# A graph layer's fourth part: additions ahead of the ranks' product, slot comparisons last

**Profile.** The page is one execution under the profiler, slowest core; times in us unless marked ns, Lnnn a source line. Parts: engine busy times, 40 slices in busy tenths (PEclk is TensorE's granted clock), DMA queues, the critical chain, the costliest instruction groups (busy, mean ns, idle before and its releaser), DMA issues. The chain is left out here.

```text
span 2954.7 us, 49074 instructions
## 1 busy us (share of the span) xinstructions
PE 2274.5 (77%) x12451; PEld 1838.3 (62%) x12451; DVE 1919.6 (65%) x4329; ACT 1188.2 (40%) x3509; POOL 1890.8 (64%) x1857
## 2 busy tenths in 40 slices
PE   3767677657988887688888877777777698439997
PEld 2555455446776666467776756666666577329996
DVE  3666666555777676577776655555555499966664
ACT  2666666543444444444444443333233122122221
POOL 1777677777777777777777776555555255542443
PEclk8998989888999999899999988999998899759999
DMA  7899988969999997699998868777777599721222
GB/s 231 251 270 268 270 236 250 242 187 292 308 282 282 280 269 227 197 288 281 285 282 276 264 193 254 232 248 233 231 241 237 176 332 323 272 89 30 43 45 37
DMA packets 306000, 681.89 MB, mean 231 GB/s; under 512 B 45371, under 2 KB 154316, under 8 KB 305562
## 3 DMA queue, kind: packets, MB, share of 16 engines
q1 hardware_dynamic: 171546, 385.89, 45.6%
q0 software_dynamic: 89264, 231.89, 23.4%
q10 hardware_dynamic: 45061, 62.61, 7.5%
HBM read 365.28 MB, written 314.93 MB: 230 GB/s over the span
## 5 line engine op out<-in xcount | busy, mean ns | idle before, releaser
L1092 POOL DMA_INDIRECT space<-msg,put_row x1664 | 1604.9, 964 | 706.9 <-issue 569.7
L964 PE MATMUL agg_ps<-held_rows,hot 128*128 128x256 f32 x2940 | 750.2, 404 | 152.8 <-DVE base L821 152.7
L964 PEld LDWEIGHTS agg_ps<-held_rows,hot 128*128 128x128 f32 x2940 | 564.2, 200 | 246.2 <-issue 138.8
L953 PE MATMUL msg_ps<-window_high,pick 128*128 128x256 f32 x1664 | 520.4, 340 | 214.7 <-ACT msg L1021 115.9
L1021 ACT ACTIVATE msg<-msg_ps,cur 128x256 f32<-128x256 f32 x1664 | 648.5, 476 | 2.9 <-PE msg_ps L954 2.9
L997 ACT ACTIVATE before_sum<-rank_ps,share_bias,share_scale 128x98 bf16<-128x98 f32 x412 | 178.1, 432 | 910.9 <-PE rank_ps L939 900.4
L953 PEld LDWEIGHTS msg_ps<-window_high,pick 128*128 128x128 f32 x1664 | 337.4, 203 | 297.6 <-ACT msg L1021 207.5
L954 PE MATMUL msg_ps<-window_low,pick 128*128 128x256 f32 x1664 | 444.9, 295 | 0.0
L856 DVE TENSOR_TENSOR found<-rank_ps,home 128x392 f32<-128x392 f32 x416 | 234.3, 563 | 213.9 <-ACT before_sum L997 213.0
L954 PEld LDWEIGHTS msg_ps<-window_low,pick 128*128 128x128 f32 x1664 | 339.4, 204 | 6.9
L811 DVE TENSOR_TENSOR hot<-held_rows,known_ps 128x640 f32<-128x640 f32 x294 | 239.9, 816 | 157.7 <-PE agg_ps L964 141.7
(11 more groups left out here) (212 smaller groups left out, 2809.3 us busy)
## 6 DMA issues: line engine op xcount, KB each, us to landing
held_rows<-space SPq DMA_DIRECT2D x294, 642.5 KB
rel<-rel_rows SPq DMA_DIRECT2D x208, 256.0 KB
held_rows<-space SPq DMA_DIRECT2D x65, 514.0 KB, 5.8
window<-h_rows SPq DMA_DIRECT2D x208, 128.0 KB
space<-msg,put_row POOLq DMA_INDIRECT x1664
space<-zero ACTq DMA_DIRECT2D x12, 1542.0 KB
more_rows<-space SPq DMA_DIRECT2D x33, 514.0 KB, 6.1
space<-zero ACTq DMA_DIRECT2D x11, 1349.2 KB, 10.1
```

Of the source, the lines that this page charges most:

```text
L953: t_.matmul(msg_ps[half][:, i, :], lhsT=pick[:, g, e0:e0 + P], rhs=high[:, g, :], start=True, stop=False)
L964: last = t_.matmul(agg_ps[ring % 2][:, 0, :], lhsT=hot[:, ring % 2, m, :], rhs=data[:, m, 0:D], start=(m == 0), stop=(m == MAIN - 1))
L1092: pool.indirect_dma_start(out=space[k % 2], out_offset=bass.IndirectOffsetOnAxis(ap=put_row[:, bt, kk:kk + 1], axis=0), in_=msg[:, bt, kk, ...
```

**Old kernel.**

| what | value |
|---|---|
| median of 3 runs | 2960.45 us |
| profiled execution, its own time | 2956.53 us |
| profiled execution, its span | 2954.7 us |
| mean granted TensorE clock (1 is full speed) | 0.917 |
| PE (TensorE) busy | 2274.5 us, 77% |
| DVE (VectorE) busy | 1919.6 us, 65% |
| ACT (ScalarE) busy | 1188.2 us, 40% |
| POOL (GpSimd) busy | 1890.8 us, 64% |
| DMA traffic | 681.89 MB, mean 231 GB/s |

**Reference program.**

```python
def _L0_gnn_ref(x, W, bias, edge_row, edge_col, edge_val):
    h = x @ W
    msgs = h[edge_col] * edge_val[:, None]
    agg = jax.ops.segment_sum(msgs, edge_row, num_segments=N_NODES)
    return agg + bias
...
x = x + _L0_gnn_ref(_layernorm(x, axis=-1), W, bias, src, dst, edge_weight)
x = x + _L0_ffn_ref(_layernorm(x, axis=-1)[None], ...)[0]   # top half by x @ wr + br
```

**Modification.** The new order of VectorE's work holds in the fourth part alone (`k == PARTS - 1`). There `add_up` of the tiles of two batches ago is called right behind `make_home`, ahead of `place`, and all of a batch's `make_hot` calls come behind `place`. Before, the first `make_hot` stood ahead of `place`, `add_up` inside it between the reduction and the rows of the places, and a second `make_hot` behind it.

```diff
                 todo = items(k, j, q, bt)
-                for item in todo[:1]:
+                ahead = 0 if k == PARTS - 1 else 1
+                for item in todo[:ahead]:
                     make_hot(k, *item)
+                if not ahead:
+                    for item in items_back(k, j, q, bt, 2):
+                        add_up(k, *item)
...
                 def sums():
-                    for item in items_back(k, j, q, bt, 2):
+                    for item in items_back(k, j, q, bt, 2) if ahead else []:
                         add_up(k, *item)
 
                 if not (last and bt == 3):
                     place(q if bt < 3 else q + 1, (bt + 1) % 4, (new_pick, sums))
                 else:
                     sums()
-                for item in todo[1:]:
+                for item in todo[ahead:]:
                     make_hot(k, *item)
```

**Forecast.** TensorE waiting for VectorE's additions was taken to bound the fourth part; a step falls from 27.2 to 21.7 us, near the GpSimd and DMA floors. 5.5 us in 20 steps saves 110 us: 2850 us, range 2822 to 2885.

**Outcome.** Faster: a run takes 4.4% less time than it did.

| what | before | after |
|---|---|---|
| median of 4 runs | 2960.77 us | 2832.93 us (2824.5 to 2835.59) |
| ratio | | 0.9563, 95% interval 0.9541 to 0.9585 |
| span of the profiled execution | 2954.7 us | 2833.8 us |
| PE busy | 2274.5 us, 77% | 2241.6 us, 79% |
| DVE busy | 1919.6 us, 65% | 1920.5 us, 68% |

The kernel is 4.4% faster. Instructions and bytes are the same; VectorE and GpSimd are busy for the same time, and TensorE for 33 us less, though it does the same matmuls.

The account below looks back on a forecast made before the run.

Parts of the forecast that it names:

- The cause: Fourth part: TensorE waits for VectorE's late additions to free its PSUM buffers, 5.96 us of each 27.2 us step.
- The comparisons: Fourth part: slots' comparisons move behind, but their sums come over 2 us later, so they should be in time.
- the floor: Fourth part: with the waits gone, next floors are GpSimd at 20.3 us and DMA near 22; 21.7 us a step taken.
- 27.2 - 6.0 = 21.2 us: Fourth part: the step time if both of TensorE's waits for additions go entirely.
- near 22 us: Fourth part: DMA share 0.79 rising to 0.93 gives 23.1 us a step in the worst stretch, about 22 by lighter ones.
- GpSimd's 16 scatters: Fourth part: 16 scatters of 0.968 us with about 0.3 us between, a close floor of 20.3 us a step.
- The number of steps: Fourth part: 5.5 us saved in each of 20 steps, 110 us in all.
- The feared way: Fourth part: additions wait at a batch's head, late comparisons stall TensorE; about 2965 us. Within 0.2% 0.02, slower 0.03.

**Why the prediction was right, and where its sum was short.**

**The cause held.** In the fourth part TensorE sums tiles of gathered rows into two PSUM buffers, and VectorE must add a buffer's sum to `base` before TensorE may use the buffer again. The forecast was that TensorE waited 5.96 us a step for these additions, since VectorE, which works in program order, first made a comparison that itself waited, then the product with the ranks, the pick and the reduction; early additions would free it. This is the main cause of the measured 4.4%: with the additions alone moved the kernel ran at 0.9585 of before, with the whole change at 0.9563, and the intervals overlap. The trace shows the wait itself go, from 87.6 us in 400 (5.96 us a step) to 3.5 us in 300 (0.24 us a step).

**The comparisons.** The forecast had them in time at their new place. They mostly were: TensorE waited nine times in 300 us, 10.5 us in all, for a comparison, in the slack that it has beside GpSimd. The forecast did not say how the gain divides. With the comparisons alone moved the ratio was 0.9788, half the gain, because VectorE then no longer stands at a comparison before it comes to the addition; with additions in front and the comparison right behind them the ratio was 0.9583. So the second half of the edit is a partial substitute for the first and adds nothing measurable to it. The trace of before has 113 us of waiting for VectorE at the comparison and 87.6 us for TensorE at the addition, and could be read either way; the gain went with the second.

**The step that was short: the floor.** The forecast was 21.7 us a step and 110 us in all; 20.2 us and 128 us were measured (128 us between the medians, 121 us between the two profiled runs). Two terms were mis-sized.

- It said that taking the waits away gives 27.2 - 6.0 = 21.2 us. It left out TensorE's clock. In the timeline of before, 1900 to 2100 us, a tile's ten matmuls took 2.39 us where no wait stood ahead of them, 3.5 to 4.1 us behind each wait of 3.49 us, and 2.40 or 3.98 us behind a wait of 2.35 us. The mean matmul took 433 ns against 387 after the change; fifty of them a step are 2.3 us. Without waits and at full clock TensorE needs 18.9 us: with one scatter a step left out it was busy without a break in the windows from 1900 to 2100 us and did 794 of these matmuls, or 15.9 steps, in 300 us. And 18.9 + 5.96 + 2.3 is 27.2, the whole step of before. The windows of before show the clock (columns: us, PE, PEld, DVE, ACT and POOL busy, granted clock, DMA share, GB/s), and the group by line of the run with one scatter fewer the pace:

```profile
2010.00:2020.00 10.00, 6.51 (x26) 5.37 (x25) 4.59 (x8) 2.09 (x8) 6.18 (x7) 0.83 0.89 298
2020.00:2030.00 10.00, 7.65 (x37) 6.05 (x37) 4.07 (x10) 2.70 (x9) 3.83 (x4) 0.83 0.45 122
2030.00:2040.00 10.00, 10.00 (x59) 8.50 (x57) 7.18 (x15) 5.55 (x19) 6.83 (x7) 1.00 0.86 271
```

```profile
L973 PE MATMUL agg_ps<-held_rows,hot 128*128 128x256 f32 x794 | 186.5, 384 | 0.9 <-DVE hot L816 0.9
```

- It said that the DMA engines would stop it near 22 us, since their share was 0.79 at 27.2 us a step and 0.93 was taken for a ceiling. The share went to 1.00, at 322 GB/s, and with two fifths of each tile's load left out the ratio stayed at 0.9584. A busy share of 0.93 was what the third part happened to need, and no limit.

What binds now is the term that the forecast had named as lying close, and sized rightly at 20.3 us: GpSimd's 16 scatters. One scatter fewer a step gave a ratio of 0.9483; one matmul in five fewer gave 0.9579. The Trainium skill says in "DMA: Bandwidth & Descriptors", section "Issuing engines are not separate DMA queues", that the time to initiate a DMA is usually small relative to the DMA itself. For a single scatter the trace agrees: GpSimd is busy with it for 0.96 us, and it lands much later. In the trace of after, the last scatter of a batch and VectorE's release by the landing of that batch, four batches on, are 5.4 us apart:

```profile
1997.75 0.96 POOL L1096 DMA_INDIRECT space<-msg,put_row  x1 [0.30 <-issue]
2003.13 0.16 DVE L864 SCALAR_TENSOR_TENSOR put_row<-edges,rank 128x4 int32<-128x4 f32 x1 [0.15 <-DMA space<-msg,put_row]
```

But the transfers of several scatters overlap, and GpSimd's own work on them does not: 1.265 us for each 128 rows, without a break, is what sets the time.

**The number of steps.** The forecast multiplied by 20. Counted by scatters, 16 a step, the part's 21 steps ran from 1770.69 to 2320.28 us before and from 1776.04 to 2200.70 us after: 549.6 and 424.7 us, so 124.9 us were saved. Here is the first scatter of the third and of the last step, before and then after:

```profile
1812.95 0.96 POOL L1092 DMA_INDIRECT space<-msg,put_row  x1 [2.09 <-issue]
...
2301.03 0.95 POOL L1092 DMA_INDIRECT space<-msg,put_row  x1 [3.32 <-issue]
```

```profile
1816.50 0.96 POOL L1096 DMA_INDIRECT space<-msg,put_row  x1 [0.30 <-issue]
...
2181.43 0.96 POOL L1096 DMA_INDIRECT space<-msg,put_row  x1 [0.30 <-issue]
```

The 18 steps from the third to the last but one took 27.1 us each before and 20.3 after, 123 us less in all. The second step gained 1.8 us, and the first and the last nothing, as their train of scatters was whole before as well. The part began 5.4 us later in the profile of after than in that of before, behind work that the change does not touch (over all eight traces it began between 1762 and 1776 us), so its last scatter moved by 119.6 us only. That the time lay near the forecast is in part luck: the gain a step was forecast too small (5.5 us against 6.8 to 7.0) and the number of steps too large (20 against 18). With 7.0 us and 20 steps the sum would have given 2820 us, outside the range.

**The feared way.** The forecast's way to a slower kernel was that an addition at the head would itself wait and hold back the ranks and scatters. It did not: only 0.5 us in 300 of VectorE's idle time ended at an addition that waited for TensorE, because each addition belongs to a sum of two batches ago. What VectorE waits for now is its buffer of scatter rows, here from the waits of after, 1850 to 2150 us (us in total, times, longest):

```profile
POOL space L1096 <- issue: 69.5, 228, 0.3
DVE put_row L864 <- DMA space<-msg,put_row: 45.9, 36, 3.3
```

VectorE runs ahead of GpSimd and stands there until a buffer is free. With fewer bytes loaded this wait stayed, at 49.6 us; with one scatter a step left out it fell to 4.3 us.

**What to carry to other kernels.**

Where an engine serves others in program order, put first the work whose input is long ready and whose output frees a buffer, and last the work that may itself wait; look for the wait of the consumer, and not only for the longest wait in the list. When an engine's waits go, take its pace from a stretch of the trace at full clock, and set it against the next engine's time per step, from a stage where that one runs without a gap. A DMA share like the 0.79 and 0.93 here can be a demand and not a ceiling: a run with fewer bytes tells which.

**What the runs showed of the hardware.**

- The DMA engines carried 316 to 333 GB/s at a share of 0.98 to 1.00 in windows of 100 us between 1900 and 2100 us (after the change, and with one scatter a step left out), with scatters of 1,028-byte rows and 642 KB loads mixed. That was no limit for the kernel: at 254 GB/s it took the same time.
- A scatter of 128 rows takes GpSimd 0.96 us and 0.30 us more until the next, whether 254 or 331 GB/s are moving: the cost did not change with DMA load. It landed later: in the trace of after, from 1750 us on, VectorE was released 53 times by the landing of a batch's scatters, 2.6 to 9.2 us (median 6.6 us) after the start of the batch's last one.
- TensorE's granted clock was 0.83 in the stretches 2010 to 2020 and 2020 to 2030 us of before, which hold its waits of 3.49 and 2.35 us, and 1.00, the level of 2.4 GHz, in the ones around them, where it was busy for 10.00 of 10 us; after the change it was 0.98 to 1.00 in the windows of 100 us from 1800 to 2100 us. By the Trainium skill, "TensorE: Matmul & The Clock Gate", section "What's actually happening", activity releases the throttle; the traces agree. Here the higher clock gave back 2.3 us a step beside the 5.96 us of waiting, an estimate from the 433 and 387 ns of a matmul.
